# Router logits computed expert-major over whole batches, counting and slot table without permuted columns, and indirect transfers that carry their own waits, in a mixture-of-experts kernel

### What is the reference?

```python
mu = x.mean(-1); var = x.var(-1)                       # x: 8 batches x 512 tokens x 256, float32
h = (x - mu) * rsqrt(var + 1e-05) * ln_g + ln_b
h_norm = (h - h.mean(1)) * rsqrt(h.var(1) + 1e-08)     # over the 512 tokens of a batch
gamma, beta = style network of subject_ids
h = h_norm * (softplus(gamma) + 1e-8)[:, None, :] + beta[:, None, :]
probs = softmax(h.reshape(-1, 256) @ router_w)         # 4096 tokens, 8 experts
gates, idx = top_k(probs, 2); gates = gates / gates.sum(-1)
hid = relu(h @ exp_w1[e] + exp_b1[e])                  # 256 -> 1024, for the 2 experts of a token
y = (hid @ exp_w2[e] + exp_b2[e]) * gate               # 1024 -> 256, summed over the 2 experts
return x + y
```

### Which lines change?

The logits of a batch are computed with the router weights, padded to 32 columns for each half of the features, as the stationary side and 512 tokens as the moving side, so that they come out with experts on partitions. Four batches fill one bank, ScalarE copies it and TensorE transposes it back to tokens on partitions. The two parts of the selection are 4 and 4 batches instead of 5 and 3, and the warm products among the logits are gone. The columns of the selection stay in the order of the expert numbers: starts and gaps of the experts are worked out by comparisons of 8 by 8 values on VectorE, and the second part's reciprocal stands among these. The additions of one element ahead of each indirect DMA are gone, there are 4 buffers for gathered rows instead of 5, and tiles are gathered 3 ahead throughout. In the main loop VectorE and TensorE look up the slots of tile t + 3 in the round of tile t, which is not shown. The diff, cut:

```diff
-BP = 5
+BP = 4
+EP = 32
...
-NHG = 5
-LEAD4 = 10
...
-            def carry(t, kind):
-                if t > 0:
-                    gp.wait_ge(s_held[kind], t)
-                gp.tensor_tensor(held_gp[:, kind:kind + 1], zero[0:1, 0:1], zero[0:1, 0:1], ALU.add).then_inc(s_held[kind], 1)
             def gather(t):
                 gp.wait_ge(s_tok, t + 1)
                 if t >= NHG:
                     gp.wait_ge(s_gate, t - NHG + 1)
-                carry(t, 0)
                 gp.indirect_dma_start(out=hg[:, t % NHG, :], out_offset=None, in_=h_dram,
...
                 gp.wait_ge(s_yo, t + 1)
-                carry(t, 1)
...
-                for u in ahead(t):
-                    gather(u)
+                if t + 3 < TILES:
+                    gather(t + 3)
...
+            def copy_logits(part):
+                act.wait_ge(s_lgt, BP * (part + 1))
+                S(lgT[part], bk_log[part][:, 0:T], ACT.Copy).then_inc(s_lgs, 1)
...
             modulate(4)
+            copy_logits(0)
             modulate(5)
...
             router_exp(0, *PARTS[0])
+            copy_logits(1)
...
-            def logits(b, half):
-                if half == 0:
-                    pe.wait_ge(s_h2, 2 * b + 2)
-                for j in range(2 * half, 2 * half + 2):
-                    for k in range(KD):
-                        at = (b * JB + j) * E
-                        ins = MM(bk_log[b // BP][:, at:at + E], hT[b][:, k * T + j * P:k * T + (j + 1) * P], rw[:, k * E:(k + 1) * E],
-                                 start=(k == 0), stop=(k == KD - 1))
+            def logits(b):
+                pe.wait_ge(s_h2, 2 * b + 2 if b < BP else max(2 * b + 2, 12))
+                i = b % BP
+                for k in range(KD):
+                    ins = MM(bk_log[b // BP][EP * i:EP * i + EP, 0:T], rw[:, k * EP:(k + 1) * EP], hT[b][:, k * T:(k + 1) * T],
+                             start=(k == 0), stop=(k == KD - 1), tile_position=(0, EP * i))
+                ins.then_inc(s_lgt, 1)
+            def logits_of_tokens(part):
+                pe.wait_ge(s_lgs, part + 1)
+                for j in range(JB):
+                    ins = nc.tensor.transpose(bk_log[part][:, j * P:(j + 1) * P], lgT[part][:, j * P:(j + 1) * P], ident)
                 ins.then_inc(s_log, 1)
...
             transposes(3, 1)
-            logits(0, 0)
+            logits(0)
             transposes(4, 0)
-            logits(0, 1)
             back(0, 0)
-            logits(1, 0)
+            logits(1)
             back(0, 1)
-            logits(1, 1)
             transposes(4, 1)
             transposes(5, 0)
             back(1, 0)
             transposes(5, 1)
-            logits(2, 0)
+            logits(2)
             back(1, 1)
-            logits(2, 1)
             transposes(6, 0)
-            logits(3, 0)
+            logits(3)
             transposes(6, 1)
             back(2, 0)
-            logits(3, 1)
             transposes(7, 0)
             transposes(7, 1)
-            logits(4, 0)
             back(2, 1)
-            logits(4, 1)
+            logits_of_tokens(0)
+            logits(4)
             back(3, 0)
-            logits(5, 0)
-            warm(3, 2)
+            logits(5)
             back(3, 1)
-            logits(5, 1)
-            warm(5, 2)
-            logits(6, 0)
-            warm(5, 2)
-            logits(6, 1)
-            warm(5, 2)
-            logits(7, 0)
+            logits(6)
+            logits(7)
             back(4, 0)
-            logits(7, 1)
+            logits_of_tokens(1)
             back(4, 1)
             for b in range(5, B):
                 for g in range(2):
@@ -619,25 +609,26 @@
             pe.wait_ge(s_cst16, 16)
             pe.wait_ge(s_sel, 2)
             MM(bk_cnt[:, 0:NBLK], ones16, selh[:, :], start=True, stop=True).then_inc(s_cnt, 1)
-            warm(20, 1)
-            pe.wait_ge(s_perm, 1)
             for h in range(NH):
-                ins = MM(bk_col[:, h:h + 1], selp[:, 1 + h * P:1 + (h + 1) * P], ones16[:, 0:1], start=True, stop=True)
+                ins = MM(bk_col[:, h:h + 1], selh[:, h * P:(h + 1) * P], ones16[:, 0:1], start=True, stop=True)
             ins.then_inc(s_ccol, 1)
+            pe.wait_ge(s_ca, 1)
+            for h in range(NH):
+                MM(bk_col[:, 4 + h:5 + h], before16, ca16[:, h:h + 1], start=True, stop=True)
+                ins = MM(bk_col[:, 6 + h:7 + h], shift16, ca16[:, h:h + 1], start=True, stop=True)
+            ins.then_inc(s_col, 1)
+            warm(10, 1)
             pe.wait_ge(s_ds, 1)
             for h in range(NH):
                 ins = MM(bk_pre[:, h * P:(h + 1) * P], dsel[:, h * P:(h + 1) * P], upto, start=True, stop=True)
             ins.then_inc(s_dp, 1)
-            pe.wait_ge(s_ca, 1)
-            MM(bk_col[:, 4:5], before16, ca16[:, 0:1], start=True, stop=True)
-            MM(bk_col[:, 5:6], ones16, ca16[:, 0:1], start=True, stop=False)
-            MM(bk_col[:, 5:6], before16, ca16[:, 1:2], start=False, stop=True)
-            MM(bk_col[:, 6:7], shift16, ca16[:, 0:1], start=True, stop=True)
-            MM(bk_col[:, 7:8], cross16, ca16[:, 0:1], start=True, stop=False)
-            MM(bk_col[:, 7:8], shift16, ca16[:, 1:2], start=False, stop=True).then_inc(s_col, 1)
             def slot_table(t, par):
+                if t == 0:
+                    pe.wait_ge(s_tbl, 1)
...
-                ve.wait_ge(s_log, j1 // JB * 2)
+                ve.wait_ge(s_log, part + 1)
                 desc_b = desc.unsqueeze(1).broadcast_to([P, n, E])
-                lg3 = bk_log[part][:, j0 * E:j1 * E].rearrange("p (j e) -> p j e", e=E)
+                lg4 = bk_log[part][:, 0:T].rearrange("p (j b e) -> p b j e", b=BP, e=EP)[:, :, :, 0:E]
                 d1_, d2_, oh1_ = (a[:, j0 * E:j1 * E] for a in (d1, d2, oh1))
                 d13, d23, oh13, tm3 = (a[:, j0 * E:j1 * E].rearrange("p (j e) -> p j e", e=E) for a in (d1, d2, oh1, tm))
-                link(V.tensor_reduce(m8[:, 0, j0:j1], lg3, AX_X, ALU.max))
-                V.tensor_tensor(d13, lg3, over(0), ALU.subtract).then_inc(s_d, 1)
+                m04 = m8[:, 0, j0:j1].rearrange("p (b j) -> p b j", b=BP)
+                link(V.tensor_reduce(m04, lg4, AX_X, ALU.max))
+                V.tensor_tensor(d1_.rearrange("p (b j e) -> p b j e", b=BP, e=E), lg4, m04.unsqueeze(3).broadcast_to([P, BP, JB, E]),
+                                ALU.subtract).then_inc(s_d, 1)
...
+            sel3 = selh[:, :].rearrange("p (e j) -> p e j", e=E)
+            dsel3 = dsel[:, :].rearrange("p (e j) -> p e j", e=E)
+            ve.wait_ge(s_sel, 2)
+            V.tensor_tensor(dsel3[:, :, 1:NJ], sel3[:, :, 1:NJ], sel3[:, :, 0:NJ - 1], ALU.subtract)
+            cnt, key, keys, less, padcnt, rank, start, gap = (es8[:, i, :] for i in range(8))
+            above, starts, prev, last_of, gap_of = (ee[:, i, :, :] for i in range(5))
+            def by_row(a):
+                return a.unsqueeze(2).broadcast_to([P, E, E])
+            def by_column(a):
+                return a.unsqueeze(1).broadcast_to([P, E, E])
             ve.wait_ge(s_cnt, 1)
-            link(V.tensor_reduce(ne[:, 0, :], bk_cnt[:, 0:NBLK].rearrange("p (e j) -> p e j", e=E), AX_X, ALU.add))
-            link(V.scalar_tensor_tensor(out=ne[:, 1, :], in0=ne[:, 0, :], scalar=float(E), in1=cst[:, C_KEY:C_KEY + E], op0=ALU.mult, op1=ALU.add))
-            link(V.max(ne[:, 2, :], ne[:, 1, :]))
-            V.tensor_copy(nei[:, 0, :], ne[:, 2, :])
-            link(V.tensor_scalar(nei[:, 4, :], ne[:, 2, :], float(E * (P - 1)), None, ALU.add))
-            V.tensor_single_scalar(nei[:, 1, :], nei[:, 0, :], E - 1, ALU.bitwise_and)
-            V.tensor_single_scalar(nei[:, 3, :], nei[:, 0, :], -E, ALU.bitwise_and)
-            link(V.tensor_single_scalar(nei[:, 5, :], nei[:, 4, :], -E * P, ALU.bitwise_and))
+            cnt3 = bk_cnt[:, 0:NBLK].rearrange("p (e j) -> p e j", e=E)
+            link(V.tensor_reduce(cnt, cnt3, AX_X, ALU.add))
+            n = mark(V.scalar_tensor_tensor(out=key, in0=cnt, scalar=float(E), in1=cst[:, C_KEY:C_KEY + E], op0=ALU.mult, op1=ALU.add))
+            n_less = mark(V.tensor_tensor(less, cnt3[:, :, NJ - 1], cnt, ALU.subtract))
+            ve.wait_ge(s_ccol, 1)
+            V.tensor_copy(ca16[:, :], bk_col[:, 0:NH]).then_inc(s_ca, 1)
+            ve.wait_ge(s_v, n)
+            n_max = mark(V.max(keys, key))
+            n_above = mark(V.tensor_tensor(above, by_column(key), by_row(key), ALU.is_gt))
+            n_up = mark(V.tensor_scalar(nei[:, 4, :], key, float(E * (P - 1)), None, ALU.add))
+            ve.wait_ge(s_v, n_max)
+            n_int = mark(V.tensor_copy(nei[:, 0, :], keys))
+            ve.wait_ge(s_v, n_above)
+            n_rank = mark(V.tensor_reduce(rank, above, AX_X, ALU.add))
+            ve.wait_ge(s_v, n_up)
+            n_pad = mark(V.tensor_single_scalar(nei[:, 5, :], nei[:, 4, :], -E * P, ALU.bitwise_and))
+            ve.wait_ge(s_v, n_int)
```

(160 more changed lines are left out.)

### What did one profiled run look like?

The page is one execution under the profiler, slowest core; times in us unless marked ns, Lnnn a source line. Parts: engine busy times, 40 slices in busy tenths (PEclk is TensorE's granted clock), DMA queues, the critical chain, the costliest instruction groups (busy, mean ns, idle before and its releaser), DMA issues.

```text
span 515.3 us, 16220 instructions
## 1 busy us (share of the span) xinstructions
PE 479.5 (93%) x5818; PEld 444.2 (86%) x5818; DVE 394.2 (76%) x1431; ACT 277.3 (54%) x836; POOL 258.6 (50%) x331
## 2 busy tenths in 40 slices
PE   7888996799989999999999999999999999999990
PEld 4688983699978999999999999899999989999990
DVE  4876348889887888888888888888888887777550
ACT  2554432566654656665666566556665655454540
POOL 0632113156654655565556565656565655455532
PEclk8776567999998999999999999999999999999996
DMA  8941246544443434444444444344434332323221
GB/s 314 391 165 42 82 146 149 162 91 104 95 87 77 99 85 94 92 109 87 92 105 94 87 93 108 92 87 91 110 89 92 68 54 44 51 46 54 33 32 21
DMA packets 37822, 51.71 MB, mean 100 GB/s; under 512 B 8064, under 2 KB 29840, under 8 KB 37488
## 3 DMA queue, kind: packets, MB, share of 16 engines
q0 software_dynamic: 13632, 18.91, 21.8%
q1 hardware_dynamic: 22016, 31.17, 19.0%
q10 hardware_dynamic: 2096, 0.60, 0.4%
HBM read 36.74 MB, written 18.11 MB: 106 GB/s over the span
## 4 chain that ended last, share of the span: by engine, by line
PE 87%; DVE 5%; DMA 3%; issue 1%; ACT 1%; POOL 1%; DVEq 0%; SPq 0%; ACTq 0%; POOLq 0%
PE bank L696 37%; PE bank L703 36%; PE bank L529 3%; PE bank L651 3%; PE bank L540 2%; PE bank L511 2%; PE bank L645 2%; PE bank L520 1%; DMA par<-in_params 1%; DMA out_rows<-yout,tok 1%; DVE tns L794 1%; DMA hg<-h_rows,tok 1%; DVE wlo L1033 0%; DVE hidlo L1048 0%; POOL whi L291 0%
## 5 line engine op out<-in xcount | busy, mean ns | idle before, releaser
L466 ACT ACTIVATE hid<-bank,par 128x128 f32<-128x128 f32 x568 | 162.5, 369 | 169.5 <-PE bank L696 169.3
L696 PE MATMUL bank<-hThi,whi 128*128 128x128 f16 x1136 | 188.3, 219 | 5.2 <-DVE wlo L1033 1.7
L696 PE MATMUL bank<-hTlo,whi 128*128 128x128 f16 x1136 | 188.2, 219 | 0.0
L696 PE MATMUL bank<-hThi,wlo 128*128 128x128 f16 x1136 | 156.4, 219 | 0.0
L703 PE MATMUL bank<-whi,hidlo 128*128 (+1 forms) x568 | 155.1, 273 | 0.0
L703 PE MATMUL bank<-whi,hidhi 128*128 (+1 forms) x568 | 155.1, 273 | 0.0
L703 PE MATMUL bank<-wlo,hidhi 128*128 (+1 forms) x568 | 155.1, 273 | 0.0
L342 POOL DMA_INDIRECT out_rows<-yout,tok x71 | 115.6, 1628 | 34.0 <-issue 33.2
L326 POOL TENSOR_TENSOR held_gp<-zero 1x1 f32<-1x1 f32 x142 | 50.5, 356 | 148.0 <-DVE tok L1024 94.1
L696 PEld LDWEIGHTS bank<-hThi,whi 128*128 (+1 forms) x1136 | 111.0, 98 | 15.3 <-issue 7.9
L1043 DVE CAST hidhi<-hid 128x512 f16<-128x512 f32 x142 | 71.4, 503 | 60.1 <-ACT hid L466 59.9
(11 more groups left out here) (163 smaller groups left out, 536.1 us busy)
## 6 DMA issues: line engine op xcount, KB each, us to landing
stage<-in_exp_w SPq DMA_DIRECT2D x64, 256.0 KB
whi<-in_x SPq DMA_DIRECT2D x8, 512.0 KB, 8.8
out_rows<-in_x SPq DMA_DIRECT2D x8, 512.0 KB, 16.3
h_rows<-wlo SPq DMA_DIRECT2D x8, 512.0 KB, 3.8
hg<-h_rows,tok POOLq DMA_INDIRECT x71, 3.3
out_rows<-yout,tok POOLq DMA_INDIRECT x71
b2row<-in_exp_b SPq DMA_DIRECT2D x1, 1024.0 KB, 20.7
par<-in_params SPq DMA_DIRECT2D x1, 493.5 KB, 6.5
```

Source lines behind the costliest of these rows:

```text
L466: ins = S(hid32[:, par, c * P:(c + 1) * P], bk_hid[half][:, (c - 4 * half) * P:(c - 4 * half + 1) * P], ACT.Relu, bias=vcol[:, bass.ds(e * ...
L696: hid_ins = MM(o, lhs[w, k], h[:, par, k * P:(k + 1) * P], start=(n == 0), stop=(n == 3 * KD - 1))
```

### What were the times without the change?

| | before |
|---|---|
| median of 3 executions | 516.13 us (515.57 to 517.37) |
| profiled execution, its own time | 517.13 us |
| span of the profile | 515.3 us |
| TensorE busy | 479.5 us, 93% |
| VectorE busy | 394.2 us, 76% |
| ScalarE busy | 277.3 us, 54% |
| GpSimd busy | 258.6 us, 50% |
| chain that ended last: TensorE's share | 87% |
| of it logits, line 529 / transposes back, line 540 | 3% / 2% |
| mean TensorE clock granted | 0.935 of full |

### Did it help?

The kernel now needs 4.3% less time.

The changed kernel took 494.31 us (493.42 to 495.70, 4 runs) against 516.75 us for the kernel before on the same chip: a ratio of 0.957, with a 95% interval of 0.9538 to 0.9601, so 22.4 us faster. The profiled execution of the changed kernel has a span of 493.6 us against 515.3, 21.7 us less. It is the longest of its four; the other three have spans of 491.4 to 492.4 us.

The account below looks back on a forecast made before the run. It took TensorE to bound the main loop, and its mostly half clock to slow the chain before the count. 516.1 - 14 (front) - 2 (after count) - 0.5 (first gather, tail) + 1 (gate stores) = 500.6, about 500.5 us; range 494 to 509.

Parts of the forecast that it names:

- Streaming saves no time by itself; it keeps the clock.: Front stage: a batch's new logits take 2.0 us at full clock against 1.6 before, but look to the clock like transposes.
- Transposes bring the clock back.: Front stage: transposes without logits between them raise the clock from 0.50; after 4.53 us of them the count runs at full clock.
- The count starts at 59 to 61 us, 14 us earlier.: End of the front stage: with the clock mostly full, the count starts near 59 to 61 us instead of 74.4.
- 53 and a selection of 5: Front stage: last logits near 53 us; a selection of 16 columns instead of 12 takes about 5 us more.
- 2 us gained after the count, 0.4 at the first gather, 1 us back for stores of gates.: After the count: register loads and column copies leave the path; first gather sooner, though gate stores may hold it.
- The main loop can give nothing.: Main loop: TensorE is busy 149.38 of 150 us from 350 us on, so the change gains nothing there.
- The additions ahead of the transfers hardly matter.: Main loop: fewer additions on GpSimd should leave it unmoved.

### Why was the prediction right, and what it missed?

The main cause of the outcome is TensorE's clock in the front stage. With the logits alone streamed over 512 tokens the kernel took 499.69 us instead of 516.9. The granted clock is 1.00 from 30 to 60 us instead of 0.50 to 0.66, and the count of the tokens by expert starts at 57.6 us instead of 74.1. Padding the old logit products with zeros from 8 to 128 columns, with nothing else changed, made the kernel 13.3 us faster at the same full clock; taking 18 warm products out made it only 2.9 us faster, at the old clock. The rest of the gain is mainly one round of the main loop, 4.2 us, which the forecast did not have.

- *Streaming saves no time by itself; it keeps the clock.* Right. A batch of new logits takes 1.83 us at full clock, where the old ones would take 1.58 us. The forecast of 2.0 us agrees with an estimate from the earlier trace rows: a batch is four instructions of 512 columns, and four transposes of 128 columns, also 512 in all, take 0.49 us, so 4 x 0.49 = 1.96 us.
- *Transposes bring the clock back.* Right in two stretches of the kernel before in which TensorE ran transposes without logits between them. From 35.41 us it ran 16, at 0.50 until 38.75 us; from 38.75 to 39.00 us the clock is 0.96, and then 1.00 until 42.0 us. From 68.55 us it ran 20, at 0.50 until 72.75 us; from 73.0 us the clock is 1.00, and still so at the count. From 50 to 60 us, among the logits, it stayed at 0.50 through 10.00 us of 10 busy, with the warm products and without them, while the logit products streamed 8 columns, so busy time in the profile is not enough to read the clock from. The 16 transposes in the chain, and the windows about the end of each stretch:

```profile
35.41 1.80 PE bank L520 x8
37.22 0.85 PE bank L540 x4
38.07 0.86 PE bank L520 x4
```

```profile
40.00:42.00 2.00, 2.00 (x21) 2.00 (x20) 1.88 (x7) 1.15 (x3) 2.00 (x5) 1.00 0.03 8
70.00:72.00 2.00, 2.00 (x11) 1.44 (x9) 1.67 (x7) 1.40 (x4) 0.46 (x1) 0.50 0.34 112
72.00:74.00 2.00, 1.75 (x11) 1.37 (x11) 0.84 (x2) 1.60 (x4) 0.80 (x3) 0.77 0.90 295
74.00:76.00 2.00, 2.00 (x21) 1.81 (x20) 1.30 (x8) 0.79 (x2) 0.36 (x2) 1.00 0.92 303
```

- *The count starts at 59 to 61 us, 14 us earlier.* Mis-sized: 16.6 us. The last logits were ready at 52.9 us as forecast (53), and the selection of 16 columns took 4.6 us (that of 12 in the kernel before took 4.3, from 68.6 to 72.9), so the count could start at 57.6. The forecast's own terms, 53 and a selection of 5, make 58; it put the count 1 to 3 us later without a term for them.
- *2 us gained after the count, 0.4 at the first gather, 1 us back for stores of gates.* The first tile's tokens were ready 6.5 us after the count reached VectorE instead of 9.2, 2.7 us sooner. But the first gather started 2.3 us after its tokens instead of 1.0, which gave 1.4 us back: it waited for the stores of gates, the last of which landed at 65.7 us, 1.4 us after the tokens. With the reciprocal that feeds them moved later, and nothing else, the first gather came 3.3 us later and the kernel took 497.18 us. The forecast had named this cost and sized it at 1 us. Its sum also takes 0.5 us for the first gather and the tail together, where its text gives 0.4 to each; the tail gained 0.3.
- *The main loop can give nothing.* This is the step that failed. It was read from the stretch after 350 us, where TensorE is 99.6% busy, and taken for the whole loop. At 152.7 us the kernel before stopped TensorE for 2.4 us, in the round in which the lead went from three tiles to four, and the clock fell to half for 3.4 us after it: 4.2 us in all. In two kernels with the same stop but a clock that stayed full the round took 8.5 us, so 2.9 of the 4.2 are the stop and 1.3 the clock. With the lead of three alone the kernel before took 513.27 us instead of 516.9, and the round lasted 5.6 us instead of 9.8. The lead of three was in the diff, and the windows of the kernel before had TensorE busy for only 91.8 of 95 us between 105 and 200 us.
- *The additions ahead of the transfers hardly matter.* Right. With them put back into the changed kernel it took 494.22 us, against 494.31, and from the count to the end 436.2 us, against 436.0.
- A cost not forecast: the clock is 0.51 from 63 to 77 us, and the loop's first 24 products take 2.74 us instead of 1.53. In all the stretch from the first gather to the y result of tile 8 is 1.1 us longer than before. With the old logits padded to 128 columns, in a kernel whose loop is that of the kernel before, the same 24 products took 2.74 us too, and from the first of them to the y result of tile 8 it took 62.0 us instead of 60.8, so the late clock may well be what costs it; no run moved the clock alone. In the kernel before the clock was back by 87 us, ahead of the first product. What sets it back later in the changed kernel was not isolated; TensorE is busy for about half of 58 to 64 us in the kernel after.

The forecast of 500.5 us lay 6.2 us above the measured time, which is only 0.3 us inside the range of 494 to 509 us. The front stage gave 2.6 us more than forecast and the round of the loop 4.2 us that were not in it; the 1.1 us lost between the first gather and the y result of tile 8 gave some back. Without the unforeseen round the time would have been near 498.5 us, an estimate from these numbers.

### What carries over to other kernels?

Where TensorE is busy but its granted clock is low, look at how many columns its products move: here products of 8 columns ran at half clock (0.50 from 50 to 60 us), and the transposes between them too, and the same products with 120 useless columns more ran at 1.00 and took 0.89 us instead of 1.51 for four. Try a small product turned round, so that its long side moves, before putting warm products between: here the first took 17.2 us off, and taking the second out took 2.9 us off. Read a loop's idle time in every stretch, not only in the steady one: a one-off step in a software pipeline, such as a second table in one round, cost 2.9 us here and, in some executions, the clock as well, another 1.3.

### What was not expected of the hardware?

- Adding zeros to products made a whole kernel 13.3 us faster (516.9 to 503.6 us): from 40 to 60 us the clock was 1.00 instead of 0.50 to 0.61.
- Eighteen warm products of 256 columns between products of 8 columns did not lift the clock: it was 0.50 from 50 to 60 us with and without them, and from 60 to 70 us 0.50 with and 0.51 without.
- A stop of TensorE of 2.4 us cost 4.2 us in all where the clock then fell to half for 3.4 us, and 2.9 us where the clock stayed full.
- A store of gates that was issued 0.6 us later landed 5.2 us after its issue, among loads of expert weights, instead of about 3; it held the first gather back by 3.3 us.
- Taking 142 small additions off GpSimd, and with them 34 us of its busy time, changed the time by nothing that could be measured (494.31 us without them, 494.22 with them).
